# Two 16-head attentions in a four-layer kernel: groups joined in pairs on the same rows, sums taken from the exponentials

**Trace summary.** How to read it: one execution, slowest core, us unless ns; L and a number is a source line. 1 busy time by engine, 2 the same in 40 slices (tenths; PEclk the granted TensorE clock), 3 DMA queues, 4 the chain that set the end, 5 groups by cost and what they waited for, 6 DMA issues and landing times.

```text
span 364.1 us, 6817 instructions; the slowest of 8 cores (363.2 to 364.1 us)
## 1 busy us (share of the span) xinstructions
PE 356.7 (98%) x2434; PEld 303.9 (83%) x2434; DVE 205.6 (56%) x539; ACT 195.7 (54%) x478; POOL 148.8 (41%) x178
## 2 busy tenths in 40 slices
PE   8999999999999999999999999999999999999996
PEld 6588889988867887798889999878999988887776
DVE  4589655568835897311365656445565555038930
ACT  3256135368953699262466555544666653428832
POOL 2235323644422642360447755543669644000010
PEclk9999999999999999999999999999999999999999
DMA  6998934713320410019996000075000000000000
GB/s 182 284 309 253 274 94 114 201 50 73 89 59 0 114 32 3 2 54 286 310 333 230 0 4 0 2 211 167 0 4 0 2 0 2 0 0 2 4 2 14
DMA packets 9381, 34.21 MB, mean 94 GB/s; under 512 B 1058, under 2 KB 2180, under 8 KB 7428
## 3 DMA queue, kind: packets, MB, share of 16 engines
q1 hardware_dynamic: 9348, 33.77, 31.8%
HBM read 33.64 MB, written 0.13 MB: 93 GB/s over the span
## 4 chain that ended last, share of the span: by engine, by line
PE 85%; DVE 9%; issue 2%; ACT 1%; DMA 1%; POOL 0%; ACTq 0%; POOLq 0%
PE ps L1637 8%; PE ps L1659 8%; PE ps L403 7%; PE ps L1670 6%; PE ps L653 5%; PE ps L1618 5%; PE ps L1648 4%; PE ps L630 3%; DVE z_a L1414 3%; PE ps L1186 2%; PE ps L380 2%; DVE z_a L1009 2%; PE ps L2064 2%; PE ps L1238 2%; PE ps L1200 2%; PE ps L1625 2%
## 5 line engine op out<-in xcount | busy, mean ns | idle before, releaser
L1858 POOL TENSOR_TENSOR z_a<-z_a,z_w 128x512 f32<-128x512 f32 x32 | 33.2, 1039 | 42.0 <-DVE z_w L1792 42.0
L1725 ACT ACTIVATE z_a<-ps,z_w 128x257 f32<-128x257 f32 x64 | 29.8, 472 | 21.3 <-DVE z_w L1784 21.3
L1734 ACT ACTIVATE z_a<-ps 128x512 f32<-128x512 f32 x32 | 19.1, 597 | 27.4 <-PE ps L1648 27.4
L609 POOL TENSOR_TENSOR w_lo<-z_s,w_hi 128x512 fp32r<-128x512 f32 x22 | 28.1, 1279 | 13.0 <-ACT w_hi L604 5.3
L1637 PE MATMUL ps<-kv_zone,z_w 128*128 128x257 f32 x128 | 32.9, 382 | 0.2
L1659 PE MATMUL ps<-z_a,kv_zone 128*128 128x256 f32 x128 | 33.0, 380 | 0.0
L1802 DVE TENSOR_SCALAR w_hi<-ps,cols 128x256 fp32r<-128x256 f32 x32 | 15.5, 484 | 27.5 <-PE ps L1659 27.5
L1323 ACT ACTIVATE z_a<-z_a 128x256 f32<-128x256 f32 x64 | 27.8, 500 | 0.7 <-DVE z_a L1414 0.5
L1784 DVE TENSOR_REDUCE z_w<-ps 128x2 f32<-128x514 f32 x32 | 22.2, 693 | 9.3 <-PE ps L1637 9.3
L1637 PEld LDWEIGHTS ps<-kv_zone,z_w 128*128 128x128 f32 x128 | 22.0, 190 | 2.8 <-DVE z_w L1775 1.0
L1405 DVE SCALAR_TENSOR_TENSOR ps<-ps,z_a 128x512 f32<-128x512 f32 x32 | 21.1, 694 | 5.2 <-PE ps L1186 5.2
(11 more groups left out here) (278 smaller groups left out, 928.5 us busy)
## 6 DMA issues: line engine op xcount, KB each, us to landing
z_s<-wkv_dram SPq DMA_DIRECT2D x32, 256.0 KB, 4.1
z_w<-w_dram SPq DMA_DIRECT2D x2, 1024.0 KB, 8.1
z_s<-wq_dram SPq DMA_DIRECT2D x1, 2048.0 KB, 9.3
z_a<-wo_dram SPq DMA_DIRECT2D x1, 2048.0 KB, 17.8
z_a<-wq_dram SPq DMA_DIRECT2D x1, 2048.0 KB, 13.9
z_w<-wo_dram SPq DMA_DIRECT2D x1, 2048.0 KB, 20.3
z_a<-fc_dram SPq DMA_DIRECT2D x2, 1024.0 KB, 24.0
z_s<-l_w_dram SPq DMA_DIRECT2D x2, 1024.0 KB, 11.8
```

The lines of the kernel that those rows point to most:

```text
L609: eng.tensor_tensor(w_lo[:, c], src, w_hi[:, c].bitcast(F32), ALU.subtract).then_inc(S("kv_lo"), 1)
L1725: m = s.activation(pr[h % 2][:, q, :], ps[:, 2 * (h % 2) + q, 0:KEYS], ACT.Exp, bias=small["neg"][h % 2][:, q:q + 1], accum_out=small["sum ...
L1858: g.tensor_tensor(part, part, wide(small["inv"][h % 2], 2, [P, TC, T]), ALU.mult).then_inc(S("l2_norm"), 1)
```

**Old kernel.**

| what | value |
|---|---|
| time of 3 runs | 366.25 us median |
| time of the profiled execution; its span | 365.99 us; 364.1 us |
| TensorE, VectorE, ScalarE, GpSimd busy in the span | 98%, 56%, 54%, 41% |
| granted TensorE clock, all 40 slices | full (9 in tenths) |
| 76 to 117 us, first attention's loop and the keys and queries after it: TensorE / VectorE / ScalarE busy | 40.2 / 29.2 / 27.1 of 41 us |
| second attention's loop (117 to 154 us): TensorE / VectorE / ScalarE busy | 35.8 / 25.6 / 25.8 of 37 us |
| idle VectorE before the masking of a group (L1405), waiting for scores, in all | 5.2 us |

**Reference program.**

```python
def attention(q, k, v, mask):                     # b, 16 heads, 256 rows, 16 channels
    scores = jnp.einsum('bhqd,bhkd->bhqk', q, k) / jnp.sqrt(jnp.float32(HD))
    scores = scores * mask - 10000.0 * (1.0 - mask)
    probs = jax.nn.softmax(scores, axis=-1)
    return jnp.einsum('bhqk,bhkd->bhqd', probs, v)
...
# x = x + attention(self) @ w_ao + b_ao ;  x = x + attention(context) @ w_co + b_co ;  x = x + mlp(x)
```

**Change tried.** The two groups of a pair now write the same 128 rows of one bank: even heads use the first 16 of their 32 rows and odd heads the last 16, with zeros in the values elsewhere, and both groups accumulate. So the result of a pair fills all 128 rows, and the inverse, its spreading, the multiplication and the output projection are done once per pair. The sum of the exponentials is no longer a column of the values but the accumulated output of each exponential on ScalarE. The masked scores go to SBUF, where the minimum is taken; TensorE's next scores wait for the masking (at_t). The parts and all pieces are put in another order on TensorE, ScalarE, VectorE and GpSimd. Some banks change, and the output weights are loaded without padding.

```diff
-        ctmp = [xT[:, n, :] for n in range(2)]
+        vb_quarters = cut(z_a, 13312, TC, NH // 2, 4, HD)
+        rin_rows = [xT[:, n, :] for n in range(2)]
         rin_wide = [xn[:, n, :] for n in range(2)]
-        ctxA = cut(z_a, 11264, NG, T)
-        rin = [cut(z_a, 14400 + TC * HPG * n, TC * HPG) for n in range(2)]
+        ctxA = cut(z_a, 11264, EC, T)
+        sums = [cut(z_a, 14360 + 2 * TC * HPG * e, TC, HPG, 2) for e in range(EC)]
+        rin = [cut(z_a, 14400 + 2 * TC * HPG * e, TC, 2 * HPG) for e in range(EC)]
         nmx = [cut(z_a, 14336 + TC * HPG * n, TC * HPG) for n in range(3)]
...
-        K_BANKS, Q_BANKS, V_BANK, TURN_BANK, OUT_BANK = (4, 0), (6, 5), 7, 4, 6
+        K_BANKS, Q_BANKS, V_BANK, TURN_BANK, OUT_BANK, SPREAD_BANK = (4, 3), (6, 5), 7, 4, 6, 2
 
         def head_of(g, j):
 
             return 2 * HPG * (g // 2) + 2 * j + g % 2
+
+        def spread_bank(e):
+
+            return ps[:, SPREAD_BANK, 0:T] if e else ps[:, OUT_BANK, T:2 * T]
...
-                    pe.wait_ge(S("at_nmx"), HPG * n)
+                    pe.wait_ge(S("at_t"), HPG * n)
...
             def context(g):
                 n = n0 + g
+                half = g % 2
                 if g == 0:
                     pe.wait_ge(S("at_v"), a + 1)
                     if OUT_BANK in EARLY_BANKS:
                         pe.wait_ge(*part_out(part + EARLY_BANKS.index(OUT_BANK)))
                 pe.wait_ge(S("at_pt"), HPG * (n + 1))
-                if n:
-                    pe.wait_ge(S("at_c"), n)
+                if half == 0 and n:
+                    pe.wait_ge(S("at_c"), n // 2)
+                if g == 1:
+                    pe.wait_ge(S("at_rows"), EC * a + 1)
                 for kc in range(2):
                     for j in range(HPG):
-                        m = pe.matmul(ps[tile_rows(j), OUT_BANK, 0:T], vb[:, kc, head_of(g, j), :], pT[HPG * (g % 2) + j][:, kc, :],
-                                      start=(kc == 0), stop=(kc == 1))
+                        m = pe.matmul(ps[tile_rows(j), OUT_BANK, 0:T], vb[:, kc, head_of(g, j), :], pT[HPG * half + j][:, kc, :],
+                                      start=(half == 0 and kc == 0), stop=(half == 1 and kc == 1), skip_group_check=True)
                 m.then_inc(S("at_o_full"), 1)
 
-            def sums(g):
-
-                pe.wait_ge(S("at_o"), n0 + g + 1)
+            def spread(e):
+
+                pe.wait_ge(S("at_wide"), EC * a + e + 1)
                 for q in range(TC):
-                    m = pe.matmul(ps[:, OUT_BANK, T + HPG * q:T + HPG * (q + 1)], ctmp[g % 2][:, q * P:(q + 1) * P],
-                                  head_spread[:, 0:P:HP], start=True, stop=True)
-                m.then_inc(S("at_e_full"), 1)
-
-            def spread(g):
-
-                pe.wait_ge(S("at_wide"), n0 + g + 1)
-                for q in range(TC):
-                    m = pe.transpose(ps[:, OUT_BANK, T + q * P:T + (q + 1) * P], rin_wide[g % 2][:, q * P:(q + 1) * P], ident[:, :])
+                    m = pe.matmul(spread_bank(e)[:, q * P:(q + 1) * P], rin_wide[e][:, q * P:(q + 1) * P], ident[:, :],
+                                  start=(e == 1 and q == 0), stop=True, is_transpose=True, skip_group_check=True)
                 m.then_inc(S("at_r_full"), 1)
 
-            def joined(k):
-
-                pe.wait_ge(S("at_c"), n0 + k + 1)
+            def joined(e):
+
+                pe.wait_ge(S("at_c"), EC * a + e + 1)
                 for c in range(TC):
-                    m = pe.matmul(banks[c][:, 0:E], ctxA[:, k, c * P:(c + 1) * P], out_pad[a][:, k, :], start=False,
-                                  stop=(k == NG - 1))
-                    if k == NG - 1:
+                    m = pe.matmul(banks[c][:, 0:E], ctxA[:, e, c * P:(c + 1) * P], out_w[a][:, e, :], start=False,
+                                  stop=(e == EC - 1))
+                    if e == EC - 1:
                         turns.close(m)
 
...
-                pe.wait_ge(S("at_pt"), HPG * (n0 + NG))
+                pe.wait_ge(S("at_t"), HPG * (n0 + NG) - TC)
...
             part_of(0)
             part_of(1)
             transposes(0, 0)
-            part_of(2)
             scores(1)
             transposes(0, 1)
+            part_of(2, (0,))
             transposes(0, 2)
+            part_of(2, (1,))
+            transposes(0, 3)
+            transposes(1, 0)
+            scores(2)
+            context(0)
+            transposes(1, 1)
+            transposes(1, 2)
             part_of(3, (0,))
-            transposes(0, 3)
+            transposes(1, 3)
             part_of(3, (1,))
-            context(0)
-            transposes(1, 0)
-            transposes(1, 1)
-            sums(0)
-            scores(2)
-            transposes(1, 2)
-            part_of(4)
-            transposes(1, 3)
             spread(0)
             transposes(2, 0)
-            part_of(5)
-            transposes(2, 1)
             scores(3)
             context(1)
+            part_of(4, (0,))
+            transposes(2, 1)
+            part_of(4, (1,))
             transposes(2, 2)
             transposes(2, 3)
-            sums(1)
-            part_of(6)
-            spread(1)
+            residual_in()
+            part_of(5)
             transposes(3, 0)
             transposes(3, 1)
+            joined(0)
+            transposes(3, 2)
             context(2)
-            transposes(3, 2)
-            sums(2)
             transposes(3, 3)
-            spread(2)
-            residual_in()
+            part_of(6, (0,))
+            spread(1)
             context(3)
-            joined(0)
-            sums(3)
+            part_of(6, (1,))
             joined(1)
-            spread(3)
-            joined(2)
-            joined(3)
 
...
-                    m = s.activation(part, part, ACT.Exp, bias=nmx[n % 3][:, TC * j + q:TC * j + q + 1], scale=-1.0)
+                    m = s.activation(part, part, ACT.Exp, bias=nmx[n % 3][:, TC * j + q:TC * j + q + 1], scale=-1.0,
+                                     accum_out=sums[g // 2][:, q, j, g % 2:g % 2 + 1])
...
-            def result_out(g):
-                n = n0 + g
-                s.wait_ge(S("at_o_full"), n + 1)
-                if n >= 2:
-                    s.wait_ge(S("at_c"), n - 1)
-                s.activation(ctmp[g % 2], ps[:, OUT_BANK, 0:T], ACT.Copy).then_inc(S("at_o"), 1)
+            def spread_out(e):
+                s.wait_ge(S("at_r_full"), EC * a + e + 1)
+                s.activation(rin_rows[e], spread_bank(e), ACT.Copy).then_inc(S("at_rows"), 1)
 
...
             for c in range(TC):
-                m = v.tensor_tensor(vb[:, c, :, 0:HD], ps[:, V_BANK, c * E:(c + 1) * E].rearrange("p (h d) -> p h d", d=HD),
-                                    row(ATT[a][5]).rearrange("p (h d) -> p h d", d=HD), ALU.add)
+                m = v.tensor_tensor(vb_quarters[:, c, :, 0:4:3, :],
+                                    ps[:, V_BANK, c * E:(c + 1) * E].rearrange("p (m h d) -> p m h d", h=2, d=HD),
+                                    row(ATT[a][5]).rearrange("p (m h d) -> p m h d", h=2, d=HD), ALU.add)
...
-                bank = two(ps[:, j, :])
-                v.scalar_tensor_tensor(out=bank, in0=bank, scalar=-(HD ** -0.5), in1=mask, op0=ALU.mult, op1=ALU.mult)\
+                if n >= SC:
+                    v.wait_ge(S("at_tr_full"), n - SC + 1)
+                v.scalar_tensor_tensor(out=sc[n % SC], in0=two(ps[:, j, :]), scalar=-(HD ** -0.5), in1=mask, op0=ALU.mult, op1=ALU.mult)\
                  .then_inc(S("at_t"), 1)
 
             def largest(g, j):
                 n = HPG * (n0 + g) + j
                 v.wait_ge(S("at_t"), n + 1)
-                if n >= SC:
-                    v.wait_ge(S("at_tr_full"), n - SC + 1)
                 for q in range(TC):
-                    m = v.tensor_tensor_reduce(out=sc[n % SC][:, q, :], in0=ps[:, j, q * T:(q + 1) * T], in1=mask_sub[:, q, :],
+                    m = v.tensor_tensor_reduce(out=sc[n % SC][:, q, :], in0=sc[n % SC][:, q, :], in1=mask_sub[:, q, :],
                                                scale=1.0, scalar=3.0e38, op0=ALU.add, op1=ALU.min,
                                                accum_out=nmx[(n0 + g) % 3][:, TC * j + q:TC * j + q + 1])
                 m.then_inc(S("at_nmx"), 1)
 
-            def inverted(g):
-                v.wait_ge(S("at_e_full"), n0 + g + 1)
-                v.reciprocal(rin[g % 2], ps[:, OUT_BANK, T:T + TC * HPG]).then_inc(S("at_rin"), 1)
-
-            def normed(g):
-                v.wait_ge(S("at_r_full"), n0 + g + 1)
-                v.tensor_tensor(ctxA[:, g, :], ps[:, OUT_BANK, T:2 * T], ctmp[g % 2], ALU.mult).then_inc(S("at_c"), 1)
+            def inverted(e):
+                v.wait_ge(S("at_p"), HPG * (n0 + 2 * e + 2))
+                v.reciprocal(rin[e].rearrange("p q n -> p (q n)"), sums[e].rearrange("p q j h -> p (q j h)")).then_inc(S("at_rin"), 1)
+
+            def normed(e):
+                v.wait_ge(S("at_rows"), EC * a + e + 1)
```

(105 more changed lines are left out.)

**Forecast.** TensorE was taken to be close to its limit in the two loops, with VectorE and ScalarE nearly balanced. Removed TensorE work of 7.1 us plus 2 us for order and idle time made 9 us, to 357 us, range 352.5 to 361.5.

**After the run.** Change in run time: +0.73%.

The kernel after takes 369.09 us (median of 10 runs) against 366.0 us before. The ratio is 1.0073, with a 95% interval of 1.0057 to 1.0089, so the change made the kernel slower by about 3 us. Two of the ten executions took about 418 us, with the cores of one half of the chip at a lower clock, and are left out of the ratio; the median of the other eight is 368.9 us.

A forecast was written before the change was run, and what follows sets the result against it.

The forecast's parts named there:

- neither VectorE nor ScalarE became the limit: In the two 16-head loops: all three engines nearly balanced, so removed TensorE work returns its own length only on this condition.
- the masked scores in SBUF: In the two loops: masked scores placed in SBUF free the banks sooner; no size of its own given.
- 7.1 us for removed sums, spreads and joins: TensorE, both attentions: sums 1.36, spreads 0.46 and joins 1.73 us removed, 3.55 us per attention.
- 2 us for better order: Both loops: 2 us added to the removed TensorE work for order and idle time.
- the old loop's close: After the last transposes are copied out: a chain about 8 us long, said to shrink to about 2.6 us.
- The prediction's way to the other side: ScalarE, 4 us later in fixed queue order, holds transposes and copies; TensorE waits; 366 us; chance 0.08 for within 1%.
- sum reads: ScalarE exponentials: 0.07 to 0.09 us each, 32 per attention, some 5 us in both, less 1.2 for result copies.
- The early release of the scores: Scores released by masking, not minimum, take away part of VectorE's 0.4 to 0.9 us idle at each group.

**Why the prediction was wrong.**

The forecast was 357 us, 9 us faster; the kernel came out at 369.09 us against 366.0, 0.7% slower.

**The main cause.** The change moved the masked scores from PSUM to SBUF, so the minimum, which adds the mask's offset from SBUF, now has two inputs in SBUF, and in both loops GpSimd is copying and subtracting weights in SBUF at the same time. Whichever of the two comes second waits for the other: minima took 0.42 us alone and up to 1.50 us beside GpSimd, 0.607 us in the mean against 0.418 before, 12.1 us more of VectorE in all for the 64 minima. With the minimum replaced by a reduction over one SBUF input, which leaves out the addition of the mask's offset, and everything else as in the change, the kernel took 357.64 us. With GpSimd's copies and subtractions cut to one column instead, it took 356.79 us; the same cut in the old kernel was worth 0.7 us. With the masked scores moved to SBUF as the only change to the old kernel, it took 385.71 us.

The Trainium skill says so in "SBUF — State Buffer", section "Who interferes with whom": a VectorE instruction with two inputs in SBUF contends with a GpSimd instruction that reads SBUF, because its second input comes through the read interface that the two share, and the one that comes second is blocked until the first is done. The traces agree: the minimum of 1.50 us stood behind GpSimd's subtraction of 1.35 us, a copy of GpSimd's behind a minimum took 0.81 instead of 0.61 us, and the masking, with one input in PSUM, was never longer than 0.69 us.

**The step that failed.** The forecast held only if neither VectorE nor ScalarE became the limit, and the prediction priced only ScalarE for that. It counted the masked scores in SBUF only as a gain, since they free the banks sooner, and gave the minimum its old length: its cost from SBUF was put at nothing. No term was written for where the inputs of the minimum lie or for what GpSimd does meanwhile, though the one was in the diff and the other in the page before. The missing term is those 12.1 us of VectorE.

**Why an added 12 us cost 11.5.** From 120 to 145 us, where the old kernel's second loop masks its scores, VectorE was busy for 4.0 to 4.6 of every 5 us already (25.6 of 37 us over the whole loop, as it idles at the loop's close), and the rest of the change made TensorE's part shorter, so VectorE had little gap to take the extra time. In the kernel after it is busy for 4.96 of 5 us between 125 and 135 us, and TensorE for 3.6 to 3.7 of 5. Part of the loss came through TensorE's clock: on the slowest core, after waits of 0.74 and 1.58 us, it was granted 0.54 in a stretch of 7 us. Cores at a mean clock of 1.000 had a span of 365.2 us on average, those at 0.991 had 366.9. That the fall goes with long waits for VectorE is read from the runs: the mean clock was 0.999 or more on every core of the old kernel and of the 357.64 and 356.79 us kernels, where TensorE's scores waited 0.7 us or less for it, and below that on most cores in the kernels where they waited 4.5 to 9.3 us. But the waits do not decide it alone: one core of the kernel after had the same two waits and kept the full clock. What decides it stays open, and so does how the 11.5 us divide between waits and clock.

**What held.** The forecast's sum, 7.1 us for removed sums, spreads and joins and 2 us for better order, gave 357 us. That is close to what the change gives without the collision: 357.64 us was measured with one SBUF input, where the two loops with the norms' starts take 69.7 us (34.7 and 35.0) instead of 78.3 before. The 8.6 us there are the 8.4 us of the whole. The split into 7.1 and 2 was not measured, so the agreement can be partly luck. One reading behind it was off: the old loop's close, from the last copied transposes at 147.64 us to the last join at 154.14, is 6.5 us long and not about 8.

**ScalarE.** The prediction's way to the other side was ScalarE, later by its sum reads and holding the transposes, with 366 us. The reads cost about what was forecast, 0.09 to 0.11 us per exponential (0.49 to 0.51 us between starts against 0.40) against 0.07 to 0.09, and they did not set the time: without them the kernel took 369.64 us. What they cost once the collision is gone is open, since that was not run; ScalarE's exponentials make up 10.7% of the chain of the 357.64 us kernel between 74 and 160 us.

**The early release of the scores.** The prediction had it as a small gain beside the main sum; it is more than that. With the minimum reading PSUM again, and so the next scores waiting for the minimum, all minima were short and the kernel still took 369.6 us: TensorE stood 8.1 us before the scores. So the new order of TensorE's queue needs the banks right after the masking. As the change is written, that takes the masked scores in SBUF, and this is what brings the collision; another order with the minimum from PSUM was not tried.

**GpSimd at the close.** The half part placed just ahead of the last join in each loop releases a split of weights on GpSimd (a copy of 0.63 us and a subtraction of 1.30 us), and this runs ahead of the norm's rstd (1.07 us); the three stand in the chain. The prediction did not see this. It seems small: the kernel with GpSimd's work cut to one column, where the split is short, is 0.85 us faster than the one with one SBUF input (357.64 - 356.79), for both loops together. The two differ in the minimum too, so it was not isolated.

**What to carry to other kernels.**

When a change moves an operand from PSUM to SBUF, count for every VectorE instruction how many of its inputs then lie in SBUF, and look in the timeline at what GpSimd reads in SBUF in the same stretch; two inputs there made a 0.42 us instruction take up to 1.50 us. Where an engine is busy for 4.0 to 4.6 of 5 us beside a TensorE at 4.7 to 5.0, its instructions have to be priced again even if the diff only changes where they read, and taking work from TensorE can make that engine the limit. An experiment that undoes one part of a change may also undo what another part leans on: here reading PSUM again removed the collision and put a wait of 8.1 us in its place, and it took one run without the second input and one without GpSimd's work to show the cause.

**What the runs showed of the hardware that was not expected.**

- The block goes both ways, by order of arrival: a minimum of 0.42 us took 1.50 us behind a subtraction of GpSimd, and copies of GpSimd of 0.61 us took up to 0.86 us behind minima. It is exact enough to be recognised in a trace: all 17 minima over 0.5 us ended 0.27 or 0.28 us after GpSimd's instruction, and the copies that started during a minimum ended 0.46 to 0.48 us after it.
- The masked scores moved to SBUF in an otherwise unchanged kernel cost 19.6 us (385.71 against 366.07), more than the 12.9 us of longer minima. TensorE waited 9.3 us for the minima there, and its mean granted clock was 0.978 on the cores with the longest spans (383.4 us on average) and 0.991 on the one with the shortest (378.8 us).
- Cores running the same program parted: in the kernel after, seven of eight had a wait of 1.57 or 1.58 us near 88 us, six of these then had 16 score records in 2.09 us, at the lower clock, and one had them in 1.15 us. It kept the clock at 1.000 and its span was 2.1 us shorter than the longest. The eighth had lost clock some 6 us earlier and was as short (364.9 us).
- Reading a sum out of an exponential of 128x256 from SBUF moved the next one by 0.09 to 0.11 us (starts 0.49 to 0.51 us apart instead of 0.40).
